# Local attention stage written out step by step, with constant waits and without three stand-in operations

**Profiler page.** How to read it: one execution, slowest core, us unless ns; L and a number is a source line. 1 busy time by engine, 2 the same in 40 slices (tenths; PEclk the granted TensorE clock), 3 DMA queues, 4 the chain that set the end, 5 groups by cost and what they waited for, 6 DMA issues and landing times. The chain is left out here.

```text
span 2065.8 us, 64555 instructions
## 1 busy us (share of the span) xinstructions
PE 1812.2 (88%) x26421; PEld 1318.3 (64%) x26421; DVE 1749.7 (85%) x2495; ACT 1352.0 (65%) x2231; POOL 1206.8 (58%) x997
## 2 busy tenths in 40 slices
PE   3166779999999999998999998999998999999994
PEld 2144546677766667675777775777676777676773
DVE  7986578889898798987989897899897899989884
ACT  3032457677776677776777776777775777777763
POOL 2224377666666566665666675666665666666641
PEclk7588989999999999999999999999999999999998
DMA  0002013223222223222223222223222222322220
GB/s 27 11 0 85 1 49 75 55 61 82 74 70 66 57 61 83 64 74 65 57 60 92 67 65 61 62 62 83 72 63 62 62 76 73 73 68 59 61 61 21
DMA packets 95157, 124.79 MB, mean 60 GB/s; under 512 B 27916, under 2 KB 42192, under 8 KB 94928
## 3 DMA queue, kind: packets, MB, share of 16 engines
q1 hardware_dynamic: 94928, 121.55, 23.4%
HBM read 20.03 MB, written 1.05 MB: 10 GB/s over the span
## 5 line engine op out<-in xcount | busy, mean ns | idle before, releaser
L1436 POOL TENSOR_TENSOR local_roped<-local_roped,local_turned 128x1024 f32<-128x1024 f32 x192 | 453.1, 2360 | 136.1 <-DVE local_roped L1497 121.5
L1429 POOL TENSOR_TENSOR local_turned<-local_normed,local_tables 128x512 f32<-128x512 f32 x384 | 502.2, 1324 | 0.0
L1110 PE MATMUL psum<-front_wqkv,local_xs_t 128*128 128x512 f32 x768 | 383.1, 623 | 20.4 <-issue 16.5
L1425 POOL TENSOR_TENSOR local_hold_p<-all_zero 128x1 f32<-128x1 f32 x192 | 117.5, 612 | 479.4 <-DVE local_normed L1491 466.7
L1485 DVE TENSOR_REDUCE local_sums<-local_squares 128x16 f32<-128x1024 f32 x192 | 232.3, 1210 | 92.4 <-ACT local_squares L1316 92.3
L1491 DVE TENSOR_TENSOR local_normed<-psum,local_rnorm 128x1024 f32<-128x1024 f32 x192 | 229.1, 1193 | 81.4 <-ACT local_rnorm L1323 60.5
L1497 DVE TENSOR_TENSOR local_roped<-local_normed,local_tables 128x1024 f32<-128x1024 f32 x192 | 265.6, 1383 | 12.3 <-DVE local_normed L1491 4.2
L1110 PEld LDWEIGHTS psum<-front_wqkv,local_xs_t 128*128 128x128 f32 x768 | 142.4, 196 | 191.9 <-issue 139.0
L1150 PE MATMUL psum<-front_v_span,local_probs_t 128*32 128x128 f32 x6144 | 208.0, 276 | 31.3 <-DVE local_normed L1491 31.0
L1123 PEld LDWEIGHTS psum<-all_ident,local_roped 128*128 128x128 f32 x1536 | 173.5, 141 | 84.0 <-issue 74.7
L1316 ACT ACTIVATE local_squares<-psum 128x1024 f32<-128x1024 f32 x192 | 197.3, 1028 | 42.6 <-PE psum L1110 42.6
(11 more groups left out here) (208 smaller groups left out, 3243.2 us busy)
## 6 DMA issues: line engine op xcount, KB each, us to landing
front_v_span<-local_v_rows SPq DMA_DIRECT2D x576, 128.0 KB, 2.4
front_v_span<-local_v_rows SPq DMA_DIRECT2D x380, 64.0 KB, 2.0
front_wqkv<-in_L_ffn_Wqkv SPq DMA_DIRECT2D x18, 512.0 KB, 4.0
front_wo<-in_L_ffn_Wo SPq DMA_DIRECT2D x6, 512.0 KB, 5.3
front_w<-in_L_ffn_W SPq DMA_DIRECT2D x6, 341.0 KB
rwkv_xin<-in_L_attn_x SPq DMA_DIRECT2D x2, 512.0 KB, 4.3
all_rotary<-in_rotary SPq DMA_DIRECT2D x1, 1024.0 KB, 6.8
out<-final_y SPq DMA_DIRECT2D x2, 512.0 KB, 3.2
```

Of the source, the lines that this page charges most:

```text
L1110: mm = pe.matmul(dst[:, c:c + 512], xs_t[:, t.s, 0:P], wqkv[:, part * INNER + c:part * INNER + c + 512], start=True, stop=True)
L1429: pool.tensor_tensor(heads(turned[:])[:, :, half:half + HALF], heads(normed[:, which, t.s, :])[:, :, HALF - half:HEAD_DIM - half], tab[:, ...
L1436: pool.tensor_tensor(roped[:, which, t.s, :], roped[:, which, t.s, :], turned[:], ALU.add).then_inc(roped_done, 1)
```

**Starting point.**

| | before |
|---|---|
| time, median of 3 (lowest, highest) | 2066.25 us (2065.49, 2071.48) |
| the profiled execution: its own time, and its span | 2068.33 us, 2065.8 us |
| TensorE products, busy | 1812.2 us, 88% of the span, 26421 instructions |
| VectorE, busy | 1749.7 us, 85%, 2495 instructions |
| ScalarE, busy | 1352.0 us, 65%, 2231 instructions |
| GpSimd, busy | 1206.8 us, 58%, 997 instructions |
| transfers that fetch instructions | 229 packets, 3.25 MB |
| mean granted TensorE clock | 0.954 of full speed |

**Task.**

```python
def attn_layer(x, Wqkv, qs, ksc, Wo):
    b, n, _ = x.shape
    q, k, v = jnp.split(x @ Wqkv, 3, -1)          # 16 heads of 64
    q = l2norm(q) * qs
    k = l2norm(k) * ksc
    q = q * cos * scale + rotate_half(q) * sin * scale
    k = k * cos * inv + rotate_half(k) * sin * inv
    out = local_attention(q, k, v)                # windows of 32, looking one window back
    return out @ Wo
...
def ffn_layer(x, g, bln, W1, b1, W2, b2):
    ...
    a, gate = jnp.split(hg, 2, -1)
    return a * jax.nn.gelu(gate, approximate=False) @ W2 + b2
for i in range(DEPTH):                            # DEPTH = 6
    x = attn_layer(shift_tokens(x), Wqkv[i], q_scale[i], k_scale[i], Wo[i]) + x
    x = ffn_layer(shift_tokens(x), ln_g[i], ln_b[i], W1[i], b1[i], W2[i], b2[i]) + x
```

**Modification.** The loops of the local stage are gone: every engine's program is written out for all 102 or so steps, each wait compares with a constant, the `hold` and `claim` operations are dropped (their waits now stand before the operation that needs them), and the copy to `xs` is dropped, so that TensorE transposes straight from `xa`.

```diff
-        def looped(eng, step, begin):
-
-            stages(step, begin)
-            with eng.Fori(0, DEPTH - 1) as l:
-                in_layer(eng, step, l)
-                for k in range(BODY + 6, BODY + NT):
-                    step(*across(l, k))
-            in_layer(eng, step, DEPTH - 1)
-            for k in range(BODY + 6, BODY + NT):
-                step(*across(DEPTH - 1, k, NT))
+        def unrolled(step, begin):
+            for k in range(begin, ALL - FIRST):
+                step(*tiles(k))
...
-                with sp.Fori(0, DEPTH - 1) as l:
-                    keep_values(Tile(l, 0, 7))
+                for l in range(DEPTH - 1):
+                    keep_values(Tile(l * NT + 7))
...
-                def claim(dst):
-
-                    pe.matmul(dst[:, 0:1], consts.ident_b[:], zero_b[:], start=False, stop=False, skip_group_check=True)
-
...
                     if p3:
                         if m2:
                             pe.wait_ge(wo_added, m2.N + 2)
-                        pe.wait_ge(xs_copied, p3.N + 1)
-                        pe.transpose(small_ps[:, 0:P], xs[:, p3.s, :], consts.ident[:]).then_inc(xst_psum, 1)
+                        pe.wait_ge(ffn_added, p3.M + 1)
+                        pe.transpose(small_ps[:, 0:P], xa[:, p3.s, p3.j + 1, :], consts.ident[:]).then_inc(xst_psum, 1)
                     if p1:
                         pe.wait_ge(kt_ready, p1.N + 1)
                         pe.wait_ge(mask_ready, p1.N + 1)
-                        claim(sim_ps)
                         similarities(p1, lower)
...
-                    if p3:
-                        act.wait_ge(ffn_added, p3.M + 1)
-                        act.copy(xs[:, p3.s, :], xa[:, p3.s, p3.j + 1, :]).then_inc(xs_copied, 1)
...
-                def hold(t, done, other_roped, other):
+                def normed_ready(t, done, other_roped, other):
                     pool.wait_ge(other_roped, other)
                     pool.wait_ge(done, t.N + 1)
-                    pool.tensor_tensor(hold_p[:], consts.zero[:], consts.zero[:], ALU.add)
```

More of the change, by code:

```diff
@@ L918, in local_stage @@
         tables = st.sbuf("tables", [P, 4, TILES, HEAD_DIM])
-        xs = st.sbuf("xs", [P, 2, DIM])
         xs_t = st.sbuf("xs_t", [P, 2, P + 1])
@@ L926, in local_stage @@
         roped = st.sbuf("roped", [P, 2, 2, INNER])
-        hold_p = st.sbuf("hold_p", [P, 1])
         turned = st.sbuf("turned", [P, INNER])
@@ L936, in local_stage @@
         o_t = st.sbuf("o_t", [P, 2, PAIRS, P])
-        zero_b = st.sbuf("zero_b", [P, 1], BF16)
         stats = st.sbuf("stats", [P, 2, 2, 6])
@@ L948, in local_stage @@
         (tables_done,
-         xs_copied, xst_psum, xst_hist, xst_ready, k_psum, q_psum, k_sq, q_sq, k_sum, q_sum, k_floor, q_floor,
+         xst_psum, xst_hist, xst_ready, k_psum, q_psum, k_sq, q_sq, k_sum, q_sum, k_floor, q_floor,
          k_ln, q_ln, k_rnorm, q_rnorm, k_normed, q_normed, k_cos, q_cos, k_sin, q_sin, k_roped, q_roped,
@@ L953, in local_stage @@
             "tables_done "
-            "xs_copied xst_psum xst_hist xst_ready k_psum q_psum k_sq q_sq k_sum q_sum k_floor q_floor "
+            "xst_psum xst_hist xst_ready k_psum q_psum k_sq q_sq k_sum q_sum k_floor q_floor "
             "k_ln q_ln k_rnorm q_rnorm k_normed q_normed k_cos q_cos k_sin q_sin k_roped q_roped "
@@ L976, in local_stage, with __init__, tiles @@
         class Tile:
[L979 to L1002, removed]
+            def __init__(self, n):
+                self.N, self.M, self.s, self.odd = n, n // 2, n % 2, n % 2 == 1
+                self.l, self.at = n // NT, n % NT
+                self.j = self.at // 2
+        FIRST, LAST, ALL = -6, 4, DEPTH * NT
+        def tiles(k):
+            return [Tile(k + d) if 0 <= k + d < ALL else None for d in range(FIRST, LAST + 1)]
         def pair(t):
             return t if t and t.odd else None
[L1008 to L1017, removed]
-        def looped(eng, step, begin):
-            stages(step, begin)
-            with eng.Fori(0, DEPTH - 1) as l:
-                in_layer(eng, step, l)
-                for k in range(BODY + 6, BODY + NT):
-                    step(*across(l, k))
-            in_layer(eng, step, DEPTH - 1)
-            for k in range(BODY + 6, BODY + NT):
-                step(*across(DEPTH - 1, k, NT))
+        def unrolled(step, begin):
+            for k in range(begin, ALL - FIRST):
+                step(*tiles(k))
         with nc.Block() as block:
@@ L1054, in _ @@
                     if n >= 2:
-                        keep_values(Tile(0, 0, n))
-                    move_values(Tile(0, 0, n))
-                with sp.Fori(0, DEPTH - 1) as l:
-                    keep_values(Tile(l, 0, 7))
+                        keep_values(Tile(n))
+                    move_values(Tile(n))
+                for l in range(DEPTH - 1):
+                    keep_values(Tile(l * NT + 7))
                     sp.wait_ge(tables_done, TILES * l + TILES)
                     front.load_scales(sp, l + 1)
[L1061 to L1065, removed]
+                    move_values(Tile(l * NT + 7))
+                    for n in range(8, 14):
+                        both(Tile(l * NT + n))
+                    keep_values(Tile(l * NT + 14))
                     sp.wait_ge(q_psum, NT * l + NT)
@@ L1069, in _ @@
                     front.load_part(sp, l + 1, 1, wk_loaded)
-                    move_values(Tile(l, 0, 14))
-                    both(Tile(l, 0, 15))
+                    move_values(Tile(l * NT + 14))
+                    both(Tile(l * NT + 15))
                     sp.wait_ge(v_psum, 2 * NT * l + 2 * NT)
                     front.load_part(sp, l + 1, 2, wv_loaded)
-                    both(Tile(l, 0, 16))
-                    both(Tile(l, 0, 17))
-                    keep_values(Tile(l, 0, 18))
+                    both(Tile(l * NT + 16))
+                    both(Tile(l * NT + 17))
+                    keep_values(Tile(l * NT + 18))
                     sp.wait_ge(wo_psum, NT * l + NT)
                     front.load_output(sp, l + 1)
[L1079 to L1082, removed]
+                    move_values(Tile(l * NT + 18))
+                    both(Tile(l * NT + 19))
+                    both(Tile(l * NT + 20))
+                    keep_values(Tile(l * NT + 21))
                     sp.wait_ge(xnt_ready, TILES * l + TILES)
                     front.load_norm(sp, l + 1)
-                    move_values(Tile(l, 0, 21))
-                    keep_values(Tile(l, 0, 22))
+                    move_values(Tile(l * NT + 21))
+                    keep_values(Tile(l * NT + 22))
                     sp.wait_ge(hid_done, 3 * TILES * l + 3 * TILES)
                     front.load_up_bias(sp, l + 1)
-                    move_values(Tile(l, 0, 22))
+                    move_values(Tile(l * NT + 22))
                     sp.wait_ge(up_psum, 2 * TILES * l + 2 * TILES)
@@ L1094, in _ @@
                 for n in range(7, NT):
-                    both(Tile(DEPTH - 1, 0, n))
+                    both(Tile((DEPTH - 1) * NT + n))
             @block.tensor
@@ L1106, in project @@
                 def project(t, part, dst, loaded, done):
-                    if t.at % NT == 0:
+                    if t.at == 0:
                         pe.wait_ge(loaded, 16 * t.l + 16)
@@ L1293, in step @@
                             pe.wait_ge(v_ready, 2 * p1.N + 2)
-                        if m5.at % NT == 1:
+                        if m5.at == 1:
                             pe.wait_ge(ffn_loaded, FFN_LOADS * m5.l + FFN_LOADS)
@@ L1306, in step @@
                         up((0, 1), up_psum)
-                looped(pe, step, -3)
+                unrolled(step, -3)
             @block.scalar
@@ L1327, in value @@
                     act.wait_ge(v_psum, 2 * t.N + e + 1)
-                    if t.l is not 0 or t.at >= 2:
+                    if t.N >= 2:
                         act.wait_ge(v_kept[t.s], KEEPS * t.M)
@@ L1374, in step @@
                             act.wait_ge(q_normed, p2.N + 1)
-                        row = 0 if p1.at % NT < 2 else 1
+                        row = 0 if p1.at < 2 else 1
                         act.copy(heads(sim_ps), consts.mask[:, row, :].rearrange("p (o k) -> p o k", o=1)
@@ L1382, in step @@
                         act.wait_ge(xst_psum, p3.N + 1)
-                        if p3.at % NT < 2:
+                        if p3.at < 2:
                             act.copy(xs_t[half:P, p3.s, 0:1], consts.zero[half:P, 0:1]).then_inc(xst_hist, 1)
@@ L1405, in step @@
                         value(p1, 1)
-                act.wait_ge(cleared, 5)
+                act.wait_ge(cleared, 4)
                 act.wait_ge(scale_loaded, front.CONSTANTS + SCALES)
                 act.preload_act_table_set("natural_log_exp_and_others")
-                looped(act, step, -3)
+                unrolled(step, -3)
             @block.gpsimd
@@ L1414, in _ @@
```

(17 more changed lines are left out.)

**After the run.** Run time went down by 2.4%.

The kernel after took 2018.66 us (median of four runs, 2014.48 to 2019.85); the kernel before, in the runs beside it, 2066.76 us (2065.49 to 2071.48). The ratio is 0.976, 95% interval 0.9738 to 0.9781: faster, by about 48 us. The profiled execution is the shortest of the four, 2014.48 us with a span of 2012.6 us; that of before was 2068.33 us with 2065.8 us.

What follows compares the result with a forecast made beforehand. TensorE and VectorE were both taken to bound the local stage where it runs evenly. From 2066 us, 45 for jumps, 8 for the claim and 2 for register waits were subtracted: 2011 us, range 1992 to 2030.

Steps and rivals of the forecast that it cites:

- 45 us on the jumps: At the end of each layer's loop body: a jump loses 11.35 us; four such jumps, 45 us, go in straight code.
- Every engine stands still together: At the jumps between layers: all engines stop at once, so the whole jump loss lies on the end of the chain.
- GpSimd has slack in every step, so its part is worth nearly nothing: Local stage, every step: GpSimd and ScalarE have slack, so dropping hold and ScalarE's 297 ns copy gains nearly nothing.
- The claim on TensorE, 8 us expected: TensorE's 168 ns one-column product leaves: 0.08 us of its 0.17 counted over 96 steps, 8 us.
- Register waits, 2 us expected: Handoffs between engines: constant waits in place of register waits shorten them by an unknown little, put at 2 us.
- The strongest way to the other side: Longer programs fetched through the values' transfer queues: stalls twice a layer, 136 us against 55 saved, 2147 us; slower 0.05.
- no new fetch stalls: Straight code of the local stage: none expected, since the body of a layer is fetched in a line already.

**Why the prediction was right, and where its steps were wrong.**

The prediction was 2011 us, range 1992 to 2030, and the kernel took 2018.66 us. The total held, in part by luck: of its four terms one was right in kind and too large, one that was put at nothing was worth 12 to 18 us, and two were worth nothing that can be seen.

Some words first. The stage's steps alternate between short and long ones (the long ones hold the feed-forward work), and a short and a long one, undisturbed, make an even pair. A turn is the place where the work goes from one layer to the next; the kernel before jumps back over a whole layer's code there, four times.

**Main cause of the outcome: the jumps over a whole layer's code.** In the kernel before, each of the four turns lost some 10 us. With only the loop over the layers written out on all engines, and everything else as before, the kernel took 2032.35 us beside 2071.18 us (0.9813): 39 of the 48 us. The prediction put 45 us on the jumps, worked out from one turn. In the trace the four turns held 42.8 us over even pairs and 4.3 us were left after; 4.2 of these 38.5 us went with hold, the one-column operation on GpSimd, so the jumps were worth about 34 us by the trace and 37 to 39 us by the ratios of the kernels without them (0.9819 for the kernel after with hold put back, 0.9813 for the kernel before with the outer loop written out), and the term was 6 to 11 us too large. One reason is seen: something else waits at a turn. With the loop written out on TensorE alone, ScalarE stood 3.86 us there for a transfer that had to release the value buffer, a wait that the jumps had covered, and with the loop written out on all engines it still stood 2.63 us at that turn.

**"Every engine stands still together" was wrong.** TensorE stood first (3.86 us, issue), and VectorE after it (6.48 us, issue), since its own jump came only when TensorE's late projection had been squared and summed. TensorE then waited 5.06 us for VectorE, and its clock fell. Stretches of 18 us of the kernel before, with the busy time of each engine, the granted clock, the share of the transfer engines and GB/s:

```profile
934.00:952.00 18.00, 16.93 (x263) 11.93 (x262) 17.09 (x27) 13.68 (x23) 10.44 (x10) 1.00 0.17 35
952.00:970.00 18.00, 14.14 (x244) 9.90 (x243) 11.22 (x13) 9.40 (x17) 11.30 (x9) 0.91 0.37 92
970.00:988.00 18.00, 12.94 (x221) 10.52 (x220) 11.10 (x19) 7.76 (x16) 8.66 (x9) 0.81 0.15 36
```

After full speed (2.4 GHz) the means of 0.91 and 0.81 hold parts at 1.2 GHz, behind TensorE's two standstills. Over the four turns of the kernel before, 327 us in all, means of 0.94 to 0.96 come to some 36 us at 1.2 GHz; the kernel after has none there. An estimate from these: the slow clock can have cost 18 us at most, and what it did cost was not separated from the standstills.

With TensorE's loop alone written out the time fell by 35 us, with VectorE's alone by 22 us, together more than the 39 of all. On TensorE's side this is partly explained: without its gap, VectorE's jump was covered by another wait at three of four turns, and TensorE's clock stayed at full speed at the last two. Why VectorE stood 4.0 to 6.5 us on issue behind a late TensorE, and 4.31 us at the one turn where it still did without, was not settled.

**"GpSimd has slack in every step, so its part is worth nearly nothing" was the step that failed.** Hold, a one-column operation on GpSimd, an engine that is busy 58% of the span, was worth 12 to 18 us: with it alone put back into the kernel after, ahead of the sine products, the time went from 2018.66 us (ratio 0.976) to 2035.22 us (0.9819), which is 12 us by the ratios and 17 by the times; the traces have it at 18 us, 14 in even pairs, which went from 35.24 back to 35.54 us, and 4 at the turns. Semaphores don't show the link; durations do. The timeline of a long step, first of the kernel before, then of the kernel after, GpSimd and VectorE:

```profile
1085.59 1.23 DVE L1497 TENSOR_TENSOR local_roped<-local_normed,local_tables 128x1024 f32<-128x1024 f32 x1
1085.65 1.21 POOL L1425 TENSOR_TENSOR local_hold_p<-all_zero 128x1 f32<-128x1 f32 x1 [2.81 <-DVE local_normed L1491]
1086.82 2.50 POOL L1429 TENSOR_TENSOR local_turned<-local_normed,local_tables 128x512 f32<-128x512 f32 x2
1088.17 1.18 DVE L1487 TENSOR_SCALAR local_sums<-local_sums 128x16 f32<-128x16 f32 x1
1089.27 1.21 DVE L1517 TENSOR_REDUCE local_total<-local_probs 128x16 f32<-128x1024 f32 x1
...
1091.99 0.19 POOL L1425 TENSOR_TENSOR local_hold_p<-all_zero 128x1 f32<-128x1 f32 x1
...
1094.33 1.28 POOL L1429 TENSOR_TENSOR local_turned<-local_normed,local_tables 128x512 f32<-128x512 f32 x1
1094.94 1.75 DVE L1497 TENSOR_TENSOR local_roped<-local_normed,local_tables 128x1024 f32<-128x1024 f32 x1
1096.61 0.30 DVE L1545 TENSOR_SCALAR local_xn<-all_xb,local_mean_var,local_rstd 128x64 f32<-128x64 f32 x1
```

```profile
1059.40 1.23 DVE L1444 TENSOR_TENSOR local_roped<-local_normed,local_tables 128x1024 f32<-128x1024 f32 x1
1059.47 3.53 POOL L1383 TENSOR_TENSOR local_turned<-local_normed,local_tables 128x512 f32<-128x512 f32 x2 [2.88 <-DVE local_normed L1438]
1061.99 1.04 DVE L1434 TENSOR_SCALAR local_sums<-local_sums 128x16 f32<-128x16 f32 x1
1062.95 1.21 DVE L1464 TENSOR_REDUCE local_total<-local_probs 128x16 f32<-128x1024 f32 x1
...
1067.86 1.28 POOL L1383 TENSOR_TENSOR local_turned<-local_normed,local_tables 128x512 f32<-128x512 f32 x1
1068.62 1.60 DVE L1444 TENSOR_TENSOR local_roped<-local_normed,local_tables 128x1024 f32<-128x1024 f32 x1
1070.14 0.30 DVE L1492 TENSOR_SCALAR local_xn<-all_xb,local_mean_var,local_rstd 128x64 f32<-128x64 f32 x1
```

The clamp on 16 numbers (L1487, L1434) takes 0.17 us for the queries, where no GpSimd operation runs beside it. For the keys it ends where GpSimd's pair of sine products ends: 1089.35 beside 1089.32 before, 1063.03 beside 1063.00 after. Hold keeps these products back. It takes 0.19 us where nothing is in its way, and 1.21 us where it starts just behind VectorE's cosine (L1497) and ends with it; the sines come after. Without hold it is the first sine product that waits for the cosine, and the pair ends 0.14 us earlier behind the cosine's start. So from the clamp to the next operation 1.10 us pass before and 0.96 after, and VectorE, which is nearly full, hands the 0.14 us on. The same happens where VectorE's key cosine meets a sine product (L1429, L1383): from its start to the next operation 1.67 us pass before and 1.52 after. Both together are the 0.30 us of the long step. (In some long steps of the kernel before hold starts ahead of the query cosine: then the clamp takes 1.03 us, the cosine starts 0.13 us later, and the pair is as long.) In the short step the clamp shrinks as much, but there VectorE has a wait for TensorE's similarities behind it, and the gain is lost in that.

**The claim on TensorE, 8 us expected, was worth nothing.** With claim and copy both put back the kernel took 2016.89 us (ratio 0.9753, the interval holds 0.976). The term was read off the 168 ns of the claim's own row; the product behind it starts no later for it.

**Register waits, 2 us expected: nothing that can be seen.** A pair in the short inner loop, with register waits, lasted 35.51 us and one with constants 35.55 us, in the same run.

**In sum** the stage shrank by 54.6 us between the two traces, beside 55 of the forecast: about 34 for the jumps, 18 for hold and 2 besides, where the forecast had 45, nothing, and 10 for claim and register waits. That the two sums agree is luck: 11 and 10 us too much stand against 20 that were not foreseen. By the ratios the split is nearer 39 and 12, so it is known to some 5 us. The 7.7 us between 2011 and the measured median are not a missing term in that trace: the profiled execution took 2014.48 us, and the other three of the same kernel 2017.56 to 2019.85 us.

The strongest way to the other side, stalls in straight code at every turn and more, came only in small. Instructions come over queues of their own in the trace (q8 and q14, the values over q1), on the same 16 transfer engines. They grew from 3.25 to 3.90 MB, and no turn of the kernel after lost more than 1.6 us over even pairs. But "no new fetch stalls" was too much: TensorE stood 1.79 us on issue there in the middle of straight code, and 2.99 us in the kernel with hold put back. Each time a block of instructions landed in the standstill, 1.3 us before the products went on. It fits a late fetch; no run tested it.

**What to carry to other kernels.**

A loop whose body is long can cost a standstill at every round, here on TensorE and VectorE each time, and the standstills of two engines need neither coincide nor add up. A loop over two steps' code cost nothing here, so write out the long loop first; the short one can stay. Before calling an engine slack, look for instructions on the busy engine whose duration varies with the same shape (0.17 and 1.04 us here) and ask what ended when they did. Read the price of a tiny operation from the start of the next one, not from its own bar.

**What the runs showed of the hardware.**

**Jumps.** Over two steps' code (26421 products and as many weight loads over 96 steps make about 1100 TensorE instructions), a jump left a pair at 35.51 us, beside 35.55 us without one. Over a layer's code TensorE stood 3.9 to 4.5 us and VectorE 4.0 to 6.5 us at the four turns of the kernel before, with nothing to wait for but issue, and ScalarE 2.4 to 2.6 us at three of them. The Trainium skill, "Runtime: NRT & Kernel Launch", section "Instruction fetch mechanics", says that an engine reads its program in line and that "a taken branch whose target isn't in the current 2-page window forces a DMA fetch of the target page before execution can continue". The trace agrees: the short loop is free and the long one is not; the window's size no run here measured.

**VectorE and GpSimd.** With two holds ahead of the sines, the same VectorE operation on 128x16 numbers took 0.17 us or 1.32 us, as it won or lost the moment between two GpSimd operations. With 1.32 us it ended within 0.03 us of GpSimd's. The Trainium skill, "SBUF — State Buffer", section "SBUF: two separate sides", has the two engines share one pair of ports under an exclusive lock held for a whole instruction, where the loser blocks and doesn't share; on VectorE's side that is for operations in a two-port mode or with two inputs from SBUF. The trace agrees: the operation is not slowed in proportion, it ends when the other does. That this operation, with one input from SBUF, runs in such a mode no run here shows. The reductions of VectorE, also with one input, keep their 1.21 us beside the same GpSimd work. It goes the other way too: GpSimd's hold took 0.19 us alone and 1.21 us behind VectorE's cosine, which has two inputs, and ended 0.04 us after it.
